# Two graph layers in one kernel: fold order at the turn from stage two to stage three changed, more places for late masks

## The chip, the cores and the metric

The kernel runs on one core of a Trainium2 chip. The metric is the device time of one execution in microseconds; the median of three runs before the change is 811.49 us (809.36 to 813.34).

## What is computed

`x` is 4096 x 128, `adj` a 4096 x 4096 matrix that is zero but for about a thousandth of its entries and the diagonal. Two layers follow each other, each added to its input and normalised:

```
out0 = adj @ (exp(-evals * t)[:, None] * (adj.T @ x))
x    = layernorm(x + out0)
Wh   = x @ W
e    = leaky_relu((Wh @ a[:128])[:, None] + (Wh @ a[128:])[None, :], 0.2)
e    = where(adj > 0 or diagonal, e, -9e15)
x    = layernorm(x + softmax(e, axis=1) @ Wh)
```

## The kernel before, in words

There are three stages, and a row of the attention matrix is a column of the kernel's tiles: a score tile has 128 of the 4096 neighbours on its partitions and 1024 rows (a chunk) along its free axis.

Stage one multiplies `adj.T @ x`, streaming `adj` from HBM. Stage two (to about 523 us) reads `adj` again in 8 groups `g` of 512 rows with 32 steps `k` each. TensorE transposes a block (L733) and multiplies it (L624, L630); ScalarE copies it out of PSUM; GpSimd (L518) and ScalarE (L920) turn it into an int8 mask, 1 where there is no edge; and SP writes the masks to `mask_dram` (L386 to L390), by quarters `s` of a group. A group's rows are finished while the next group runs (`finish_back`, `keep_dst`, `project`).

Stage three goes over 4 chunks `c` of 1024 rows with 32 tiles `t` each. For each tile VectorE or GpSimd makes scores (a **lift**, L1141 on VectorE with the shift in PSUM or, for the first 24 tiles of chunk 0, with `first_shift` in `turned`; L541 on GpSimd, after ScalarE's `bend`, L936). For each pair `j` of tiles GpSimd issues an accumulating DMA that adds the pair's mask, 1 MB in fp32, to the scores (`add_mask`, L544 to L549). It is issued only when both lifts are done, in the order of `j`, and GpSimd makes its own lift of the next pair ahead of it. ScalarE takes the exponential (L926) and TensorE multiplies with the values (`attend`, L764, four records per tile). Lifts of chunk `c + 1` can go ahead once the tile of chunk `c` has been used.

The shift is a bound on each row's scores. It comes from a **fold**: a running minimum over the neighbours' `minus_dst` plus mask (`take_nearest`, L1180 to L1206; L1193 into `nearest` while `n < IN_FIRST`, L1195 and L1200 into PSUM banks 2 and 3 afterwards). There are 64 fold tasks `(c, j)`, one for each chunk and pair, with two VectorE instructions each (`i` = 0, 1). Each needs its mask, 256 KB, loaded by SP (`load_pens`, L395 to L405). When the 16 tasks of a chunk are done, TensorE transposes the minimum (`turn_nearest`, L705), VectorE reduces it (`find_least`, L1147), TensorE spreads it (`spread_least`, L714), and VectorE makes the shift (`make_shift`, L1155 and L1159) and a copy of it in SBUF for GpSimd (`keep_shift`, L1176).

The order of the tasks is written out by hand: `BACK_TASKS` and `FOLD_STEPS` for stage two, `FIRST_TASKS` for the turn, `LATE_TASKS` and `LATE_STEPS` (steps of chunks 1 and 2, after that tile's lift) for the rest. Before the change, 34 tasks are in stage two, 6 at the turn and 24 late ones. A mask's buffer (`pen_place`) is one of eight: 0 and 1 are `pens`, 2, 3, 4 and 7 lie in `turned`, and 5 and 6 lie on the first quarter of `nearest`, that of chunk 0, which is free once chunk 0's minimum has been transposed. Places 2 and 3 lie where `first_shift` is and places 4 and 7 where `first_sum` is. A load waits for the fold that used its place before; in stage two `pens_wanted` works out after which quarter (steps 8s to 8s + 7) SP may issue it:

```python
free = user_before(n) is None or folded_at(user_before(n)) <= (g, KP * (s + 1) - 2)
if not free or (2 * c + 1) * SLOTS + j // (KP // 2) >= g * SLOTS + s or folded_at(n)[0] > g + 1:
    break
```

SP is one queue in program order. After stage two: the remaining loads of the turn with the write of the last x1 rows between them, the load of x1 group 0, then for each step of chunks 1 to 3 the loads of `LATE_STEPS`; at step (1, 12) stands the load of x1 group 1, which waits for `join_sums` (`sumT_ready`), and from (1, 26) on writes of result rows and further loads. VectorE's order at the turn (L1274 to L1302) is written out too.

Chunk 0 uses two shifts: `first_shift` for tiles 0 to 23, whose partial sum in PSUM banks 0 and 1 ScalarE copies to `first_sum` (L998, after the exponential of tile 28), and the final one for tiles 24 to 31. `scale_first_sum` (L1304 to L1307) multiplies the copy with the factor between the two; `join_sums` (L1256 to L1263) adds the second sum, when the last tile of chunk 0 is through, and so frees banks 2 and 3 for the late folds.

`HAND_PAIRS`, `HANDS` and `load_hand` are empty before the change: they issue nothing.

## Time and profile before

| | us |
|---|---|
| median of 3 runs | 811.49 |
| the profiled execution | 812.62 |
| its span in the trace | 810.9 |
| busy: TensorE, VectorE, ScalarE, GpSimd | 755.3, 645.9, 607.4, 414.4 |
| DMA moved | 246.05 MB, 303 GB/s on the mean |

A span is the time from the first to the last instruction; 1.7 us lie around it. All starts below are us from the start of the span. L12 is line 12 of the kernel. PE is TensorE, DVE is VectorE, ACT is ScalarE, POOL is GpSimd and SP is SyncE. "SPq" marks a DMA issued by SP; its duration is the time of issuing and not that of the transfer. q0 is the queue of the DMAs that GpSimd issues, q1 that of SP's. In the DMA share, 1.00 stands for all 16 engines having a packet in work; packets of two queues can overlap, so a little over 1 can be read.

### The profile page before, as it was taken

To read this page: it belongs to the slowest core of one execution; us is meant where nothing else is said; L and a number is where in the kernel's file an instruction comes from. 1 tells how busy PE (TensorE), PEld (TensorE's weight loads), DVE (VectorE), ACT (ScalarE), POOL (GpSimd) and SP (SyncE) were. 2 spreads that over 40 slices of the span, in tenths; PEclk is the share of its full clock that TensorE was granted. 3 is DMA by queue.
4 is the path that set the end of the run, shared out by engine and by line. 5 is a ranking of instruction groups with operands and counts; after the bars stand their busy time and mean duration, and the time that the engine had idled before them with its cause. 6 is when DMAs were issued, how large, how long until landed. Compare 5 with 4: busy or idle time off the path is not lost.

```text
span 810.9 us, 10818 instructions
## 1 busy us (share of the span) xinstructions
PE 755.3 (93%) x3350; PEld 518.4 (64%) x3350; DVE 645.9 (80%) x878; ACT 607.4 (75%) x903; POOL 414.4 (51%) x296
## 2 busy tenths in 40 slices
PE   4999999999999999999999999989888598999994
PEld 3788888888888888778886665545333253454441
DVE  4999999998765676779899968888689988989702
ACT  5788888887877878667776657868676787888584
POOL 1000000004676766668777568811966779679900
PEclk9999999999999999999999999999999989999998
DMA  8999999996889898879989885994999999999992
GB/s 329 416 415 417 415 417 416 415 411 260 275 289 304 285 317 276 293 272 323 340 288 334 280 293 145 270 274 116 265 306 301 273 298 296 293 291 285 288 284 73
DMA packets 100228, 246.05 MB, mean 303 GB/s; under 512 B 5810, under 2 KB 59220, under 8 KB 83796
## 3 DMA queue, kind: packets, MB, share of 16 engines
q1 hardware_dynamic: 90624, 178.28, 61.0%
q0 software_dynamic: 9216, 67.11, 30.4%
q8 instruction: 22, 0.36, 0.2%
q14 instruction: 26, 0.21, 0.1%
q10 hardware_dynamic: 340, 0.08, 0.0%
HBM read 174.15 MB, written 20.97 MB: 241 GB/s over the span
## 4 chain that ended last, share of the span: by engine, by line
PE 54%; DMA 14%; DVE 10%; issue 9%; POOL 8%; ACT 3%; SPq 1%; DVEq 0%; ACTq 0%; POOLq 0%
PE ps L588 21%; PE ps L630 10%; PE ps L764 8%; PE ps L733 8%; DMA mask_dram<-mask 7%; POOL mask L518 5%; DMA late_rows<-mask_dram 4%; PE ps L624 4%; DVE ps L1200 3%; DMA turned_pens<-mask_dram 2%; DVE nearest L1193 1%; PE ps L714 1%; POOL late_rows L541 1%; POOL late_rows L548 1%; DMA work<-in_adj 1%
## 5 line engine op out<-in xcount | busy, mean ns | idle before, releaser
L518 POOL TENSOR_SCALAR mask<-adjT_high 128x512 int8<-128x512 f32 x104 | 171.2, 1649 | 259.7 <-ACT adjT_high L954 249.5
L1042 DVE TENSOR_TENSOR adjT_low<-ps,adjT_high 128x512 fp32r<-128x512 f32 x200 | 133.7, 685 | 54.4 <-ACT adjT_high L954 53.7
L1042 DVE TENSOR_TENSOR split_low<-work,split_high 128x1024 fp32r<-128x1024 f32 x128 | 156.2, 1225 | 17.7 <-ACT split_high L836 6.8
L836 ACT ACTIVATE split_high<-work 128x1024 fp32r<-128x1024 f32 x128 | 135.4, 1061 | 35.1 <-PE ps L588 27.4
L733 PEld LDWEIGHTS ps<-ident,work 128*128 128x128 f32 x1024 | 126.9, 141 | 49.8 <-issue 26.5
L954 ACT ACTIVATE adjT_high<-ps 128x512 fp32r<-128x512 f32 x200 | 117.2, 597 | 48.9 <-PE ps L733 44.8
L733 PE MATMUL ps<-ident,work 128*128 128x128 f32 x1024 | 153.5, 273 | 0.0
L764 PE MATMUL ps<-work,values 128*128 128x512 f32 x256 | 116.9, 609 | 7.5 <-ACT work L926 7.5
L764 PE MATMUL ps<-late_rows,values 128*128 128x512 f32 x256 | 114.7, 600 | 5.1 <-ACT late_rows L926 4.9
L588 PE MATMUL ps<-split_high,adjT_high 128*128 128x512 f32 x256 | 100.8, 394 | 10.9 <-DVE split_low L1042 10.9
L588 PE MATMUL ps<-split_high,adjT_low 128*128 128x512 f32 x256 | 100.3, 392 | 0.0
L588 PE MATMUL ps<-split_low,adjT_high 128*128 128x512 f32 x256 | 100.3, 392 | 0.0
L630 PE MATMUL ps<-adjT_high,split_high 128*128 128x512 f32 x200 | 95.5, 477 | 5.0 <-DVE adjT_low L1042 4.7
L764 PEld LDWEIGHTS ps<-work,values 128*128 128x128 f32 x256 | 48.5, 194 | 67.6 <-issue 53.8
L764 PEld LDWEIGHTS ps<-late_rows,values 128*128 128x128 f32 x256 | 47.7, 192 | 67.4 <-issue 51.9
L926 ACT ACTIVATE work<-work,bias_dst 128x1024 f32<-128x1024 f32 x64 | 70.8, 1143 | 23.8 <-DMA work<-mask_dram 23.8
L926 ACT ACTIVATE late_rows<-late_rows,bias_dst 128x1024 f32<-128x1024 f32 x64 | 70.6, 1137 | 23.9 <-DMA late_rows<-mask_dram 23.9
L630 PE MATMUL ps<-adjT_low,split_high 128*128 128x512 f32 x200 | 78.8, 394 | 0.0
L630 PE MATMUL ps<-adjT_high,split_low 128*128 128x512 f32 x200 | 78.0, 390 | 0.0
L541 POOL TENSOR_TENSOR late_rows<-base_rows,late_rows 128x1024 f32<-128x1024 f32 x25 | 71.4, 2936 | 0.1
L541 POOL TENSOR_TENSOR work<-base_rows,work 128x1024 f32<-128x1024 f32 x22 | 63.0, 2949 | 7.6 <-DVE base_rows L1176 7.6
L920 ACT ACTIVATE mask<-adjT_high 128x512 int8<-128x512 f32 x96 | 60.0, 625 | 7.5 <-DMA mask_dram<-mask 7.5
(112 smaller groups left out, 1163.3 us busy)
## 6 DMA issues: line engine op xcount, KB each, us to landing
work<-in_adj SPq DMA_DIRECT2D x64, 1024.0 KB, 11.3
work<-in_adj SPq DMA_DIRECT2D x32, 2048.0 KB, 9.4
work<-mask_dram POOLq DMA_DIRECT2D x32, 1024.0 KB, 10.3
late_rows<-mask_dram POOLq DMA_DIRECT2D x32, 1024.0 KB, 8.8
mask_dram<-mask SPq DMA_DIRECT2D x64, 256.0 KB, 8.6
turned_pens<-mask_dram SPq DMA_DIRECT2D x34, 256.0 KB, 4.3
pens<-mask_dram SPq DMA_DIRECT2D x30, 256.0 KB, 5.1
x_rows<-in_x SPq DMA_DIRECT2D x32, 64.0 KB, 8.4
```

Source lines behind the costliest of these rows:

```text
L518: nc.gpsimd.tensor_scalar(mask[:, batch % MASKS, first:first + GW], turned_part(g, k), 0.0, None, ALU.is_le).then_inc(masks_pool, 1)
L541: nc.gpsimd.tensor_tensor(halves(score_tile(t)), base_rows[:, c % 2, :, :], halves(score_tile(t)), ALU.subtract).then_inc(lifted_pool, 1)
L588: mm = nc.tensor.matmul(ps[:, 2 * q + b, :], xs[:, s, :], adjs[:, cols], start=(first and s == 0 and n == 0), stop=(last and s == SLOTS - ...
L624: nc.tensor.matmul(ps[:, 4 + g % 2, :], filtered[:, m, :], adjT_whole[:, m % 4, :], start=(m == 0), stop=(m == TILES - 1)).then_inc(adjT_u ...
L630: mm = nc.tensor.matmul(ps[:, 4 + g % 2, :], ys[:, m, :], adjs, start=(m == 0 and n == 0), stop=(m == TILES - 1 and n == 2))
L733: mm = nc.tensor.transpose(ps[:, k % 4, u * P:(u + 1) * P], work[:, s, c:c + P], ident[:, :])
L764: mm = nc.tensor.matmul(ps[:, bank + b, :], values[:, t, :], score_tile(t)[:, b * GW:(b + 1) * GW], start=(t in starts), stop=(t in stops))
L836: nc.scalar.activation(piece_parts(q)[0], work[:, s, q * PIECE:(q + 1) * PIECE], ACT.Copy)\
L920: nc.scalar.activation(mask[:, batch % MASKS, first:first + GW], turned_part(g, k), ACT.Relu, bias=1.0, scale=-1.0 / TINY).then_inc(masks_ ...
L926: nc.scalar.activation(score_tile(t), score_tile(t), ACT.Exp, bias=bias_dst[:, t:t + 1], scale=-SCALE)\
L954: nc.scalar.activation(part[:, k % 4, :], ps[:, k % 4, :], ACT.Copy)\
L1042: return nc.vector.tensor_tensor(low, whole, high.bitcast(fp32), ALU.subtract)
```

## The change

- Tasks (2, 8) and (2, 9) are folded in group 7 of stage two, between (1, 11) and (0, 12), at steps 14, 17, 20 and 23. That leaves 22 late tasks: 11 in chunk 1 (six of chunk 2, five of chunk 3) and 11 in chunk 2.
- The turn's VectorE order: lifts 20 and 21 go ahead of `find_least(1)`, the sixth task of the turn goes behind `make_shift(0, 1)`, lifts 22 to 25 go ahead of `find_least(2)`. On TensorE the transposes of chunk 0's minimum go from behind tile 8 to behind tile 9, and the spreading from behind tile 10 to behind tile 12.
- `scale_first_sum` goes from behind tile 2 of chunk 1 to behind tile 6, `join_sums` from behind tile 6 to behind tile 8, and the first late fold from step 7 to step 9.
- The late loads go over six places, 5, 6, 0, 1, 2, 3, instead of 2, 3, 0, 1; so the wait for `factor_used` moves from the first late load to the fifth, and the first two wait for `nearest_turned` 2. SP's first batch of loads after stage two counts `IN_BACK + 4` instead of `IN_BACK + 2`.
- The empty hand-loaded pairs are deleted.

```diff
@@ -92,17 +87,17 @@
     def chunk_tasks(c, pairs):
         return [(c, j) for j in pairs]
 
-    THIRD = 8
+    THIRD = 10
     BACK_TASKS = {
         2: chunk_tasks(0, (0, 1)),
         3: chunk_tasks(0, (2, 3)),
         4: chunk_tasks(0, (4, 5)) + chunk_tasks(1, range(5)),
         5: chunk_tasks(1, (5,)) + chunk_tasks(0, (6, 7)) + chunk_tasks(1, (6, 7)),
-        6: chunk_tasks(0, (8, 9)) + chunk_tasks(1, (8, 9)) + chunk_tasks(2, range(THIRD)) + chunk_tasks(0, (10, 11)),
-        7: chunk_tasks(1, (10, 11)) + chunk_tasks(0, (12, 13)),
+        6: chunk_tasks(0, (8, 9)) + chunk_tasks(1, (8, 9)) + chunk_tasks(2, range(8)) + chunk_tasks(0, (10, 11)),
+        7: chunk_tasks(1, (10, 11)) + chunk_tasks(2, (8, 9)) + chunk_tasks(0, (12, 13)),
     }
     FIRST_TASKS = chunk_tasks(1, (12, 13)) + chunk_tasks(0, (14, 15)) + chunk_tasks(1, (14, 15))
-    LATE_TASKS = {1: chunk_tasks(2, range(THIRD, PAIRS)) + chunk_tasks(3, range(4)), 2: chunk_tasks(3, range(4, PAIRS))}
+    LATE_TASKS = {1: chunk_tasks(2, range(THIRD, PAIRS)) + chunk_tasks(3, range(5)), 2: chunk_tasks(3, range(5, PAIRS))}
     TASKS = [task for g in range(2, GROUPS) for task in BACK_TASKS[g]]         + FIRST_TASKS + LATE_TASKS[1] + LATE_TASKS[2]
     FOLD_STEPS = {
         2: (10, 14, 18, 22),
@@ -110,10 +105,10 @@
         4: tuple(range(4, 32, 2)),
         5: tuple(range(8, 28, 2)),
         6: tuple(range(0, 24)) + (27, 28, 29, 30),
-        7: (6, 7, 8, 11, 27, 28, 29, 30),
+        7: (6, 7, 8, 11, 14, 17, 20, 23, 27, 28, 29, 30),
     }
-    LATE_STEPS = {1: (7, 8, 9, 11, 12, 13, 15, 16, 18, 20, 22, 24),
-                  2: (0, 2, 4, 6, 8, 10, 12, 14, 16, 18, 20, 22)}
+    LATE_STEPS = {1: (9, 10, 11, 12, 13, 14, 15, 16, 18, 20, 22),
+                  2: (0, 2, 4, 6, 8, 10, 12, 14, 16, 18, 20)}
     IN_BACK = sum(len(BACK_TASKS[g]) for g in range(2, GROUPS))
     IN_FIRST = IN_BACK + len(FIRST_TASKS)
     IN_SIXTH = IN_BACK - len(BACK_TASKS[GROUPS - 1])
@@ -124,7 +119,7 @@
             return n % 5
         if n < IN_FIRST:
             return (0, 1, 4, 7)[(n - IN_SIXTH) % 4]
-        return (2, 3, 0, 1)[(n - IN_FIRST) % 4]
+        return (5, 6, 0, 1, 2, 3)[(n - IN_FIRST) % 6]
 
     def use_of_place(n):
 
@@ -400,17 +391,11 @@
                     sp.wait_ge(nearest_taken, 2 * (user_before(n) + 1))
                 elif pen_place(n) in (2, 3, 4, 7):
                     sp.wait_ge(setup_done, 1)
-                if n == IN_FIRST:
+                elif pen_place(n) in (5, 6):
+                    sp.wait_ge(nearest_turned, 2)
+                if n == IN_FIRST + 4:
                     sp.wait_ge(factor_used, 1)
                 sp.dma_start(pen_places[pen_place(n)], mask_dram[j, c, :, :, :]).then_inc(pens_in[pen_place(n)], 16)
...
 
             def load_x(g):
                 sp.dma_start(x_rows[:, :, :], rows_of_group(x, g)).then_inc(xg_in, 16)
@@ -454,7 +439,7 @@
                 sp.wait_ge(x1_ready, GROUPS + i + 1)
                 sp.dma_start(rows_of_group(out, i), x1_rows[:, i % 2, :, :]).then_inc(y_out[i % 2], 16)
 
-            n = load_many_pens(max(IN_BACK + 2 - n, 0))
+            n = load_many_pens(max(IN_BACK + 4 - n, 0))
             sp.wait_ge(x1_ready, GROUPS)
             sp.dma_start(rows_of_group(x1_dram, GROUPS - 1), x1_rows[:, (GROUPS - 1) % 2, :, :])\
                 .then_inc(x1_out[(GROUPS - 1) % 2], 16)
@@ -462,12 +447,8 @@
             for i in range(2):
                 sp.wait_ge(x1_out[i], 16 * GROUPS // 2)
             load_x1(0)
...
                     if t in LATE_STEPS.get(c, ()):
                         n = load_many_pens(1)
                     if (c, t) == (1, 12):
@@ -786,10 +767,10 @@
                             project_values(GROUPS - 1)
                         if t == 7:
                             project_src(GROUPS - 1)
-                        if t == 8:
+                        if t == 9:
                             pe.wait_ge(src_ready, GROUPS)
                             turn_nearest(0, 1)
-                        if t == 10:
+                        if t == 12:
                             spread_least(1)
                         if t == 16:
                             pe.wait_ge(shift_made, 2)
@@ -1281,23 +1262,22 @@
             keep_dst(GROUPS - 1)
             take_both(n + 2)
             take_both(n + 3)
-            lifts(18, 19)
+            lifts(18, 19, 20, 21)
             for b in range(2):
                 find_least(1, b)
             take_both(n + 4)
-            take_both(n + 5)
-            n += len(FIRST_TASKS)
             dve.wait_ge(sumT_ready, GROUPS)
             for b in range(MASKS):
                 dve.wait_ge(mask_out[b], GROUPS * SLOTS // MASKS * 32)
             make_shift(0, 1)
-            lifts(20, 21)
+            take_both(n + 5)
+            n += len(FIRST_TASKS)
+            lifts(22, 23, 24, 25)
             for b in range(2):
                 find_least(2, b)
-            lifts(22, 23)
             keep_shift(0)
             nc.vector.tensor_tensor(first_shift, first_shift, shift, ALU.subtract).then_inc(shift_change, 1)
-            lifts(24, 25, 26, 28, 30)
+            lifts(26, 28, 30)
             make_shift(1, 2)
             keep_shift(1)
 
@@ -1311,9 +1291,9 @@
                 for t in range(TILES):
                     if t not in POOL_TILES[c]:
                         lift(c, t)
-                    if c == 1 and t == 2:
+                    if c == 1 and t == 6:
                         scale_first_sum()
-                    if c == 1 and t == 6:
+                    if c == 1 and t == 8:
                         join_sums()
                     if t == 14 and c < JOINED:
                         finish = finish_attention(2 * c - 2)
```

## Rows read from the trace of the kernel before

**Rows 1.** The page, DMA share in 40 slices of 20.3 us each, in tenths.

```profile
DMA  8999999996889898879989885994999999999992
```

**Rows 2.** Stretches: length, busy us (instructions) by engine, PEclk, DMA share, GB/s.

```profile
545.00:570.00 25.00, 24.84 (x94) 14.06 (x95) 20.96 (x23) 20.99 (x21) 4.94 (x4) 1.00 0.46 124
625.00:635.00 10.00, 8.32 (x22) 3.32 (x20) 9.57 (x16) 8.46 (x15) 7.16 (x6) 1.00 0.87 237
645.00:650.00 5.00, 0.32 (x1) 0.32 (x2) 5.00 (x6) 3.75 (x11) 5.00 (x4) 0.62 0.99 267
700.00:720.00 20.00, 16.97 (x54) 8.93 (x53) 17.02 (x29) 17.31 (x28) 17.15 (x12) 0.91 1.03 285
770.00:790.00 20.00, 20.00 (x48) 8.74 (x46) 0.00 (x0) 16.32 (x27) 0.00 (x0) 1.00 1.04 285
```

**Rows 3.** The chain of waits, its last long piece: start, us, what.

```profile
766.09 26.29 DMA late_rows<-mask_dram
```

**Rows 4.** Timeline of TensorE: start, us, line, operation, count, [idle before <- releaser].

```profile
649.68 3.66 PE L714 MATMUL ps<-ident,least 128*128 128x128 f32 x16 [6.12 <-DVE least L1147]
...
711.20 1.94 PE L705 MATMUL ps<-ident,nearest 128*128 128x128 f32 x8 [3.03 <-DVE nearest L1197]
...
793.60 5.60 PE L764 MATMUL ps<-late_rows,values 128*128 128x512 f32 x12 [1.22 <-ACT late_rows L926]
```

**Rows 5.** DMA queues from 571 to 792 us: packets, MB, share.

```profile
q0 software_dynamic: 7534, 54.78, 90.5%
q1 hardware_dynamic: 9315, 9.21, 12.5%
```

**Rows 6.** Timeline of VectorE.

```profile
508.37 5.22 DVE L1141 SCALAR_TENSOR_TENSOR work<-slope_src,slope_dst,turned 128x1024 f32<-128x1024 f32 x4 [5.15 <-PE ps L733]
...
524.42 0.69 DVE L1113 TENSOR_TENSOR x_rows<-ps,x_rows 128x512 f32<-128x512 f32 x1 [1.56 <-PE ps L637]
...
538.08 2.70 DVE L1193 SCALAR_TENSOR_TENSOR nearest<-turned_pens,minus_dst,nearest 128x1024 f32<-128x1024 int8 x2 [1.05 <-DMA turned_pens<-mask_dram]
542.30 2.70 DVE L1193 SCALAR_TENSOR_TENSOR nearest<-turned_pens,minus_dst,nearest 128x1024 f32<-128x1024 int8 x2 [1.52 <-DMA turned_pens<-mask_dram]
...
587.95 3.85 DVE L1307 TENSOR_TENSOR turned<-turned 128x1024 f32<-128x1024 f32 x1 [7.10 <-ACT turned L998]
...
597.46 1.29 DVE L1195 TENSOR_SCALAR ps<-turned_pens,minus_dst 128x1024 f32<-128x1024 int8 x1 [1.23 <-DMA turned_pens<-mask_dram]
```

**Rows 7.** Timeline of SP: DMA issues.

```profile
524.87 0.99 SPq L405 DMA_DIRECT2D turned_pens<-mask_dram  x2
530.23 0.37 SPq L459 DMA_DIRECT2D x_dram<-x_rows  x1
...
591.89 0.80 SPq L405 DMA_DIRECT2D turned_pens<-mask_dram  x2
```

**Rows 8.** DMA queues from 529 to 534 us, and one transfer issued then (us to landing).

```profile
q0 software_dynamic: 173, 1.29, 93.2%
q1 hardware_dynamic: 283, 0.14, 12.3%
...
x_dram<-x_rows SPq DMA_DIRECT2D x1, 256.0 KB, 15.6
```

**Rows 9.** Groups of VectorE, 523 us to the end: busy, mean ns, idle before.

```profile
L1141 DVE SCALAR_TENSOR_TENSOR late_rows<-slope_src,slope_dst,ps 128x1024 f32<-128x1024 f32 x31 | 38.3, 1270 | 0.0
...
L1155 DVE SCALAR_TENSOR_TENSOR base_rows<-ps,slope_src 128x512 f32<-128x512 f32 x8 | 5.5, 689 | 6.1 <-PE ps L714 6.0
...
L1147 DVE TENSOR_REDUCE least<-ps 128x4 f32<-128x512 f32 x8 | 5.3, 683 | 3.6 <-PE ps L705 3.6
```

**Rows 10.** Timeline of GpSimd.

```profile
567.62 2.37 POOL L541 TENSOR_TENSOR late_rows<-base_rows,late_rows 128x1024 f32<-128x1024 f32 x1
571.27 0.88 POOL L548 DMA_DIRECT2D late_rows<-mask_dram  x1 [1.29 <-DVE late_rows L1141]
...
629.89 0.88 POOL L548 DMA_DIRECT2D late_rows<-mask_dram  x1 [2.84 <-DVE late_rows L1141]
```

More of the change, by code:

```diff
@@ L72, in build @@
     JOINED = CHUNKS - 1
-    HAND_PAIRS = {0: (), 1: (), 2: (), 3: ()}
-    def others(c, wanted):
-        return tuple(t for t in range(TILES) if t // 2 not in HAND_PAIRS[c] and wanted(t))
     POOL_TILES = {
         0: (27, 29, 31),
-        1: others(1, lambda t: t % 2 == 1),
-        2: others(2, lambda t: t % 2 == 1),
-        3: others(3, lambda t: t % 5 in (2, 4)),
+        1: tuple(t for t in range(TILES) if t % 2 == 1),
+        2: tuple(t for t in range(TILES) if t % 2 == 1),
+        3: tuple(t for t in range(TILES) if t % 5 in (2, 4)),
     }
@@ L153, in pens_wanted @@
         return n
-    HANDS = [(c, j) for c in range(CHUNKS) for j in HAND_PAIRS[c]]
-    HAND_PLACES = (5, 6)
     def lifts_by(engine, c, t):
@@ L350, in build @@
         lifted_pool = sem("lifted_pool")
-        hand_masked = sem("hand_masked")
         left_attended = sem("left_attended")
@@ L402, in load_pens @@
                     sp.wait_ge(setup_done, 1)
-                if n == IN_FIRST:
+                elif pen_place(n) in (5, 6):
+                    sp.wait_ge(nearest_turned, 2)
+                if n == IN_FIRST + 4:
                     sp.wait_ge(factor_used, 1)
                 sp.dma_start(pen_places[pen_place(n)], mask_dram[j, c, :, :, :]).then_inc(pens_in[pen_place(n)], 16)
-            def load_hand(h):
-                c, j = HANDS[h]
-                if h < len(HAND_PLACES):
-                    sp.wait_ge(nearest_turned, 2)
-                else:
-                    sp.wait_ge(hand_masked, 2 * (h - len(HAND_PLACES) + 1))
-                sp.dma_start(pen_places[HAND_PLACES[h % 2]], mask_dram[j, c, :, :, :]).then_inc(hand_in[h % 2], 16)
             def load_x(g):
@@ L464, in _ @@
             load_x1(0)
-            h = 0
             for c in range(1, CHUNKS):
                 for t in range(TILES):
-                    if t % 2 == 0 and t // 2 in HAND_PAIRS[c]:
-                        load_hand(h)
-                        h += 1
                     if t in LATE_STEPS.get(c, ()):
```

## The prediction

> **What bounds the kernel now.** I read the page's forty slices first, then the busy time by stretches, the DMA queues, the chain of waits, and the timelines of SP, VectorE, GpSimd and TensorE. The slices [rows 1] show two halves: in the first the DMA digits are 8 or 9 but for one; in the attention stage they fall twice (slices 25 and 28 from the left) and are then 9 to the last slice but one. The stretches [rows 2] say it in numbers: share 0.46 of the DMA engines between 545 and 570 us, 1.04 where they carry almost nothing but accumulating mask adds (770 to 790 us, 285 GB/s), and almost that everywhere from 571 us on. Full load is thus 1.04, and the idle time left is 0.17/1.04 of 10 us = 1.6 us at 625 to 635, 0.2 us at 645 to 650 and 0.2 us at 700 to 720. The chain that ends last confirms it [rows 3]: the last add is issued at 766.09 and needs 26.29 us to land, behind the adds queued ahead of it, and TensorE then waits 1.22 us for the exponential of that tile at 793.60 [rows 4]. From there 17 us of tail follow, which the change does not touch. So **the end is set by when the DMA queue becomes full for good and by how much it must still carry**; VectorE, which paces the adds of chunk 1 by its lifts, sets the first.
>
> Price of a load of a fold mask (256 KB) in the full stretch [rows 5]: q0's 54.78 MB of adds cost 192 us at 285 GB/s; 221 us less those less the 2 us idle above leave 27 us for q1's 9.21 MB, 2.9 us per MB, so 0.76 us per load. Bounds: 0 (if it only filled gaps) and 0.92 us (0.262 MB at 285 GB/s).
>
> **Part 1: two more folds in stage two.** Tasks (2, 8) and (2, 9) give four VectorE instructions of 1.3 us (two took 2.70 us [rows 6]), 1.2 us apart with nothing to wait for, at steps 14, 17, 20 and 23 of group 7. Three fall into the 5.15 us that VectorE waits for TensorE ahead of 508.37 [rows 6]; the fourth comes after lift 9 and shifts lifts 10 and 11, keep_dst and the next folds by 1.2 us, which the 1.56 us wait ahead of 524.42 [rows 6] takes up. Cost 0; at worst, with that cover gone, 1.2 us. The POOL masks beside them may stretch, but none is last there.
>
> But the places move. Their loads take the slots at the end of group 6 in which (0, 12) and (0, 13) were loaded; these take the slots of (1, 12) and (1, 13); (1, 12) goes to quarter 2 of group 7, behind that quarter's mask write, in time; (1, 13), whose place 7 is free only from step 23, goes to quarter 3, behind the last mask writes, as first of three loads where two stood at 524.87 [rows 7]. Now the stretch 529 to 534 [rows 8]: q0 has 173 packets with 1.29 MB, q1 283 packets with 0.14 MB. While adds are in flight, what SP issues crawls, and VectorE waited for both loads of 524.87: until 538.08 and 542.30 [rows 6]. The third transfer in that queue, the write of x1 rows of 530.23, landed after 15.6 us, at 545.8 [rows 7, 8]. So after the change (1, 13) lands at 538.1, (0, 14) at 542.3, (0, 15) at 545.8. VectorE takes (1, 13) ahead of keep_dst, at 538.1 where it had nothing to wait for, and ends (0, 15) at 548.6 instead of 544.9: **3.7 us later**. project_src and the exponentials behind it on ScalarE wait 2 us longer for keep_dst; tiles 8 and 9 are ready by then.
>
> **Part 2: the new order behind it.** From 548.6: lifts 18 to 21 (4.8), find_least (1.2), (1, 14) (2.7), make_shift (4 x 0.69, 2.7), (1, 15) (2.7), lifts 22 to 25 (4.8), find_least (1.2), keep_shift (1.2) = 21.3, to 569.9 (kinds in [rows 6, 9], where a start follows the last one's in some 0.08 us less than its length). TensorE's transposes (now after tiles 9 and 12) are ready each time, so the 3.6 us for which find_least waited on them [rows 9] go. Before, keep_shift was done for GpSimd's lift of 567.62 [rows 10]. GpSimd's order is lift 27, add 12: the lift starts at 569.9, 2.4 us, and add 12 is issued at 572.3 where it was 571.27: **+1.0 us**. Adds 10 and 11 come earlier, but into time in which the DMA engines were idle. VectorE's lifts of chunk 1 begin at 578.4, as before. Bounds of this term: -2.4 us (if the three loads land early enough that (0, 15) is not late, the whole list ends 3.4 us sooner) and +4.7 us (rival 3).
>
> **Part 3: scaling and joining later.** The scaling waited 7.10 us for ScalarE's copy and took 3.85 us [rows 6], beside GpSimd lifts. Now lifts 4 and 6 go ahead of it, so adds 2 to 5 of chunk 1 are issued 2 to 6 us earlier. The wait shrinks to about 5.5 us; whether the scaling then takes 3.85 us or the 1.2 of other row-wide instructions does not count, since VectorE next waits for the join, and the join waits for TensorE's last tile of chunk 0, which hangs on adds 12 to 15 and is 1.0 us later: it ended at 597.46 - 1.23 = 596.2 [rows 6], and now ends at 597.2. (The Trainium skill's GPSIMD Engine Reference, section 8, Key points, says that the two engines contend for SBUF when a VectorE instruction has two SBUF inputs. By that rule the scaling, again among GpSimd's lifts, stays near 3.85 us.) The first late fold needs no DMA wait any more. VectorE is then 0.3 us earlier with one lift more done (1.2): **a lead of 1.5 us**. As the number of late folds ahead of lifts 16 to 24 is the same in both orders, it is still 1.5 us at lift 18, the one that releases add 9 (629.89, GpSimd 2.84 us idle for it [rows 10]); from lift 26 on, a fold less, it is 4.2 us.
>
> **Part 4: six places.** Four loads go ahead of factor_used: they waited until 591.89 [rows 7], now they are issued at 550 us, into idle DMA time; two tasks went to stage two. Of 24 loads in the full stretch 18 remain, 4.6 us less to carry. But before add 9 that relief is worth nothing: there VectorE paces the adds. After add 9, 11 loads remain instead of 12: -0.8 us. SP's added wait, for nearest_turned (549.7), stands ahead of the first late load; behind it are late loads and the load of x1 group 1, which waits for the join anyway, and VectorE wants the first only at 597. Its wait for factor_used now stands ahead of the fifth late load, wanted at 608.
>
> **Sum** at the last landing: -1.5 (lead at add 9) -0.8 (one load) -0.4 (idle of 645 to 650 and of 700 to 720, covered by the lead of 4.2) = -2.7 us. The demand alone (+1.0 - 4.6 - up to 2) would give -3.6 to -5.6: the pace of VectorE binds first. The profiled execution took 812.62 us with a span of 810.9; it becomes 809.9. It lay 1.1 us above the median of 811.49, so the forecast is 808.8.
>
> **Rivals.** (1) The late pens are not late: q1 gets more in its gaps than I take, (0, 15) is there by 542.3. Then the chunk starts 3.4 us sooner: -6.1, 805.4. For it: q1 moved unevenly; against: it was the third transfer of that queue that landed at 545.8. (2) The DMA share is high only because adds queue, and VectorE and TensorE are the bound: TensorE's 6.12 us wait for least at 649.68 shrinks by the 4.2 us lead, the slow 3.66 us group behind it (clock 0.62 at 645 to 650 [rows 2], so mostly the lower level of 1.2 GHz, after some 6 us idle) is quick again (-1.9), the 3.03 us wait at 711.20 for the last late fold goes, and with it 1 us of slow clock, and the 1.22 of 793.60 [rows 4]: -11.3, 800.2. Against: 285 GB/s without a break to 790. (3) Slower: the three loads crawl behind the adds in flight, and (0, 15), last of them, has one add more served ahead of it, 1.05 MB at 285 GB/s [rows 2] or 3.7 us: it lands at 549.5, everything behind it is 3.7 us later, and the sum becomes +1.0: 812.5. It decides from 548.5 on, where the sum is zero. The Trainium skill's DMA: Bandwidth & Descriptors (Queues, rings and completion order) has each DMA engine go round-robin between queues by whole packets, which speaks against this change: small packets get one turn for each big one, and [rows 8] agree (7.5 KB against 0.5 KB a packet). By that rule the time is this rival's. I hold it less likely because the x1 write of 545.8 had the same 1.3 MB of SP's queue up to its end that (0, 15) will have. That the change does nothing in effect is excluded: loads and folds do move.
>
> **Chances.** Forecast 0.52, rival 1 0.18, rival 2 0.12, rival 3 0.18. A measurement of this kernel can tell about 0.5% (4.1 us) from no change. The forecast's own spread of 2.5 us puts 0.28 of it beyond -4.1; with most of rival 1 and all of rival 2 that makes faster 0.42. Of rival 3 and the forecast's upper end 0.15 lie beyond +4.1 (also if the extra folds stretch GpSimd's last masks). The rest, 0.43, is within. The range runs from 803 (below rival 1) to 813.5 (just above rival 3), leaving out rival 2 and the tail of rival 3.
>
> **What would show it.** Right: VectorE waits for pens at (1, 13) to (0, 15), the latter until about 546; add 12 near 572; the first late fold near 597 with no DMA wait; the issue of add 9 of chunk 1 near 628; DMA share 1.04 to about 789; the last add landing 2 to 4 us sooner. Wrong: no wait at (0, 15), or a wait past 548; a gap in the DMA share after 650; TensorE waiting for anything but the last add.

## The result and the profile after

The median after the change is 821.1 us (820.9 to 823.55, 3 runs) against 811.49 before: a ratio of 1.0129, 95% interval 1.0079 to 1.0178. The kernel is 1.3% slower, above the forecast range of 803 to 813.5 us. The profiled execution took 821.1 us with a span of 819.3, 8.4 us longer than the span before.

The page's DMA share, against [rows 1]: the two falls are still there, though shallower (slices 24 and 25 read 7 and 28 reads 5, where 25 read 5 and 28 read 4), and after them slices 29 and 31 read 8 and 7 where they were 9, so full load begins with the 32nd, from 635 us.

```profile
DMA  8999999997879987979898977985897999999992
```

The stretches, with the columns of [rows 2]:

```profile
545.00:570.00 25.00, 21.30 (x67) 11.03 (x68) 23.27 (x26) 19.21 (x20) 1.71 (x2) 0.85 0.59 172
625.00:635.00 10.00, 9.96 (x24) 4.20 (x23) 9.70 (x15) 6.46 (x6) 4.47 (x4) 0.88 0.45 126
645.00:650.00 5.00, 3.94 (x16) 2.27 (x17) 4.87 (x11) 3.01 (x3) 3.71 (x3) 1.00 1.08 305
700.00:720.00 20.00, 19.05 (x53) 8.55 (x52) 19.57 (x37) 17.90 (x23) 17.15 (x12) 1.00 1.05 286
770.00:790.00 20.00, 19.72 (x47) 7.93 (x46) 2.79 (x15) 13.03 (x18) 2.48 (x3) 1.00 1.05 287
```

From 645 us on the DMA engines are as full as before. What is lost is lost ahead of that: the share at 625 to 635 is 0.45 where it was 0.87. The chain of waits ends as in [rows 3], on the last adds:

```profile
768.83 32.02 DMA late_rows<-mask_dram
802.08 5.60 PE ps L745 x12
```

TensorE's last wait of 1.22 us stood at 793.60 [rows 4] and one of 1.23 us now stands at 802.08, 8.5 us later. VectorE's timeline, against [rows 6] (L1174 and L1176 are the folds, L1122 the lift, L1287 the scaling, L1243 the join; the line numbers are those of the changed kernel, 19 or 20 fewer than before):

```profile
521.35 2.87 DVE L1122 SCALAR_TENSOR_TENSOR work<-slope_src,slope_dst,turned 128x1024 f32<-128x1024 f32 x2
524.24 0.69 DVE L1094 TENSOR_TENSOR x_rows<-ps,x_rows 128x512 f32<-128x512 f32 x1
...
545.58 2.70 DVE L1174 SCALAR_TENSOR_TENSOR nearest<-turned_pens,minus_dst,nearest 128x1024 f32<-128x1024 int8 x2 [11.63 <-DMA turned_pens<-mask_dram]
...
548.65 5.54 DVE L1174 SCALAR_TENSOR_TENSOR nearest<-pens,minus_dst,nearest 128x1024 f32<-128x1024 int8 x4
...
593.18 11.71 DVE L1287 TENSOR_TENSOR turned<-turned 128x1024 f32<-128x1024 f32 x1 [4.38 <-ACT turned L979]
604.82 1.27 DVE L1122 SCALAR_TENSOR_TENSOR work<-slope_src,slope_dst,ps 128x1024 f32<-128x1024 f32 x1
606.01 0.68 DVE L1243 TENSOR_TENSOR sumT<-ps,turned 128x512 f32<-128x512 f32 x1
606.72 0.69 DVE L1243 TENSOR_TENSOR turned<-ps,turned 128x512 f32<-128x512 f32 x1
607.55 1.29 DVE L1176 TENSOR_SCALAR ps<-nearest_pens,minus_dst 128x1024 f32<-128x1024 int8 x1
```

There are two losses. VectorE waits 11.63 us for mask (1, 13), the first of the three loads, and then folds (0, 14) and (0, 15), four instructions, without a wait. (0, 15) ends at 548.65 + 5.5 = 554.1 us. And the scaling takes 11.71 us where it took 3.85. GpSimd, against [rows 10] (L510 opens the diagonal in the last masks, L529 issues an add, L522 is its lift):

```profile
522.85 2.01 POOL L510 TENSOR_SCALAR_AFFINE_SELECT mask<-mask 128x128 int8<-128x128 int8 x4
524.81 1.80 POOL L529 DMA_DIRECT2D work<-mask_dram  x2
...
575.58 2.36 POOL L522 TENSOR_TENSOR late_rows<-base_rows,late_rows 128x1024 f32<-128x1024 f32 x1 [3.71 <-DVE base_rows L1157]
577.90 0.86 POOL L529 DMA_DIRECT2D late_rows<-mask_dram  x1
...
599.53 4.27 POOL L522 TENSOR_TENSOR work<-base_rows,work 128x1024 f32<-128x1024 f32 x1
606.38 0.89 POOL L529 DMA_DIRECT2D work<-mask_dram  x1 [2.58 <-DVE work L1122]
...
638.64 0.89 POOL L529 DMA_DIRECT2D late_rows<-mask_dram  x1 [1.57 <-DVE late_rows L1122]
```

Three things are to be seen. The diagonal opening takes 2.01 us; before, it stood at 522.74 and took 1.03. SP's last mask writes wait for it (`diagonal_open`), the three loads stand behind those writes in SP's program, and adds 5 and 6 stand behind the opening in GpSimd's. So all of them come 1.1 us later. Add 12 of chunk 0 is issued at 577.90 (571.27 before). GpSimd's last lift ends at 599.53 + 4.27 = 603.80, and the scaling, which had begun 10.6 us earlier, ends 1.1 us after that. Add 9 of chunk 1 stands at 638.64, 8.75 us later than in [rows 10], and so the end is 8.5 us later.

That an opening can take 2 us was to be seen in the kernel before. Each of the 8 groups has one (L529 in the line numbers of that kernel). Six took 1.02 or 1.03 us, as this one in the first group, beside VectorE instructions that read one operand from PSUM:

```profile
200.05 1.87 DVE L1042 TENSOR_TENSOR adjT_low<-ps,adjT_high 128x512 fp32r<-128x512 f32 x3
200.27 1.03 POOL L529 TENSOR_SCALAR_AFFINE_SELECT mask<-mask 128x128 int8<-128x128 int8 x4
```

Two took 2.01 and 1.94 us, both beside a fold, which reads two row-wide operands from SBUF; the first of them:

```profile
379.77 1.38 DVE L1193 SCALAR_TENSOR_TENSOR nearest<-turned_pens,minus_dst,nearest 128x1024 f32<-128x1024 int8 x1
379.78 2.01 POOL L529 TENSOR_SCALAR_AFFINE_SELECT mask<-mask 128x128 int8<-128x128 int8 x4
```

SP's issues, against [rows 7]: mask writes, three loads of the turn, and the first four late loads, which wait for nearest_turned.

```profile
524.96 0.91 SPq L381 DMA_DIRECT2D mask_dram<-mask  x2
525.97 0.50 SPq L398 DMA_DIRECT2D turned_pens<-mask_dram  x1
526.56 1.95 SPq L398 DMA_DIRECT2D pens<-mask_dram  x2
...
555.96 0.80 SPq L398 DMA_DIRECT2D nearest_pens<-mask_dram  x2
556.85 0.86 SPq L398 DMA_DIRECT2D pens<-mask_dram  x2
```

### The profile page after: what moved, and what is told of

It is laid out like the page before. It is cut to its first block and busy times, and to the rows that moved or that the text cites. A ratio compares the mean times of both kernels' runs of the same rounds, so it can differ in the third digit from the quotient of the medians.

```text
span 819.3 us, 10818 instructions
## 1 busy us (share of the span) xinstructions
PE 760.3 (93%) x3350; PEld 516.0 (63%) x3350; DVE 653.4 (80%) x878; ACT 606.8 (74%) x903; POOL 408.4 (50%) x296
## 5 line engine op out<-in xcount | busy, mean ns | idle before, releaser
L499 POOL TENSOR_SCALAR mask<-adjT_high 128x512 int8<-128x512 f32 x104 | 166.1, 1598 | 266.8 <-ACT adjT_high L935 248.0
L745 PE MATMUL ps<-work,values 128*128 128x512 f32 x256 | 119.2, 614 | 7.8 <-ACT work L907 7.8
L745 PE MATMUL ps<-late_rows,values 128*128 128x512 f32 x256 | 117.6, 611 | 8.0 <-ACT late_rows L907 7.9
L569 PE MATMUL ps<-split_high,adjT_high 128*128 128x512 f32 x256 | 100.5, 393 | 10.6 <-DVE split_low L1023 10.6
L1174 DVE SCALAR_TENSOR_TENSOR nearest<-turned_pens,minus_dst,nearest 128x1024 f32<-128x1024 int8 x48 | 65.3, 1361 | 13.8 <-DMA turned_pens<-mask_dram 11.6
L522 POOL TENSOR_TENSOR late_rows<-base_rows,late_rows 128x1024 f32<-128x1024 f32 x25 | 71.9, 2959 | 3.7 <-DVE base_rows L1157 3.7
```

Source lines behind the costliest of these rows:

```text
L499: nc.gpsimd.tensor_scalar(mask[:, batch % MASKS, first:first + GW], turned_part(g, k), 0.0, None, ALU.is_le).then_inc(masks_pool, 1)
L522: nc.gpsimd.tensor_tensor(halves(score_tile(t)), base_rows[:, c % 2, :, :], halves(score_tile(t)), ALU.subtract).then_inc(lifted_pool, 1)
L569: mm = nc.tensor.matmul(ps[:, 2 * q + b, :], xs[:, s, :], adjs[:, cols], start=(first and s == 0 and n == 0), stop=(last and s == SLOTS - ...
L745: mm = nc.tensor.matmul(ps[:, bank + b, :], values[:, t, :], score_tile(t)[:, b * GW:(b + 1) * GW], start=(t in starts), stop=(t in stops))
L1174: taken = nc.vector.scalar_tensor_tensor(rows, pen, here, rows, ALU.add, ALU.min)
```

## The experiments

Two theories stood after this. **Theory S**: the scaling behind tile 6 is starved by GpSimd's lifts. **Theory P**: the extra folds lengthen VectorE's stage-two list, this stretches the opening, and the microsecond lost there makes the loads of the turn crawl behind the adds. The rival to both is that the new task order or the six places cost by themselves. All ratios are to the kernel before, measured beside it on the same chip. Four chips were used (e1 to e4, e5 to e8, e9 to e11, e12), so kernels of different groups are compared through their ratios.

| kernel | ratio, 95% interval | last opening starts | add 9 of chunk 1 | **turn**: between the two | TensorE's last wait ends | add 9 to there |
|---|---|---|---|---|---|---|
| before | 1 | 522.74 | 629.89 | 107.1 | 793.60 | 163.7 |
| after | 1.0129, 1.0079 to 1.0178 | 522.85 | 638.64 | 115.8 | 802.08 | 163.4 |
| e1 | 1.0092, 1.0051 to 1.0134 | 522.66 | 635.45 | 112.8 | 799.20 | 163.8 |
| e2 | 1.0053, 1.0027 to 1.0078 | 519.14 | 631.49 | 112.4 | 795.01 | 163.5 |
| e3 | 1.0043, 1.0020 to 1.0066 | 521.74 | 630.82 | 109.1 | 794.29 | 163.5 |
| e4 | 1.0135, 1.0108 to 1.0163 | 519.91 | 637.68 | 117.8 | 801.40 | 163.7 |
| e5 | 0.9941, 0.9924 to 0.9958 | 522.16 | 623.49 | 101.3 | 786.85 | 163.4 |
| e6 | 0.9999, 0.9973 to 1.0026 | 521.88 | 628.96 | 107.1 | 793.00 | 164.0 |
| e7 | 1.0003, 0.9973 to 1.0032 | 520.71 | 626.16 | 105.4 | 790.37 | 164.2 |
| e8 | 1.0114, 1.0075 to 1.0154 | 521.51 | 635.55 | 114.0 | 798.98 | 163.4 |
| e9 | 0.9920, 0.9889 to 0.9951 | 522.96 | 623.38 | 100.4 | 787.12 | 163.7 |
| e10 | 1.0029, 1.0002 to 1.0056 | 523.30 | 631.37 | 108.1 | 795.50 | 164.1 |
| e11 | 1.0048, 1.0019 to 1.0076 | 521.85 | 627.84 | 106.0 | 791.92 | 164.1 |
| e12 | 0.9930, 0.9906 to 0.9955 | 522.09 | 622.62 | 100.5 | 786.04 | 163.4 |

Two things are to be seen. From add 9 of chunk 1 to TensorE's last wait it is 163.4 to 164.2 us in all fourteen kernels: what the change costs or gives is decided ahead of add 9. And the last opening on GpSimd starts anywhere between 519.1 and 523.3 us, in kernels that differ in little or nothing up to there, so the absolute times of two profiled executions can differ by some us that no edit made. The column **turn** takes this out: 107.1 us before, 115.8 after. It is read below for the size of single terms, the ratios of the medians for the verdicts. Each turn is of one execution. Against the kernel before, the two agree within 2.4 us for every kernel but e11, whose turn is 1.2 us shorter while its median is 0.5% longer.

**e1: the kernel after, mask (1, 13) loaded a quarter of a group earlier.**

```diff
-        7: (6, 7, 8, 11, 14, 17, 20, 23, 27, 28, 29, 30),
+        7: (6, 7, 8, 11, 14, 17, 20, 22, 27, 28, 29, 30),
```

> The changed kernel with one number different: the last fold of task (2, 9) in group 7 stands at step 22 instead of 23, so its place is free one step earlier and SP may load (1, 13) in quarter 2, ahead of the last mask writes. Theory 1 (what SP queues behind the last mask writes gets through only when the adds pause, and that one late load costs 5 to 7 us of the loss): VectorE waits for no pen at (1, 13), for (0, 14) until 538 to 540, and ends (0, 15) between 545 and 549 instead of 554.1; add 12 of chunk 0 is issued at 569 to 573 instead of 577.9; the scaling still takes 10 us or more; time 814 to 817 beside 821.1 of the changed kernel. Rival A (the late load is absorbed before the DMA queue is full for good): the waits go the same way, but the time stays at 820 to 822.

818.18 us. (1, 13) was folded without a wait; (0, 14) waited 5.89 us until 542.53 and (0, 15) ended at 548.5, the very time forecast. The opening stayed at 2.01 us and the scaling took 11.56. The turn is 3.0 us shorter. (0, 14) landed later than expected, add 12 of chunk 0 came at 574.69, and the time missed the expected 814 to 817. So the position of one load is a small part of the loss, 0.4% with intervals that overlap.

**e2: the kernel after, scaling back behind tile 2. e3: both edits.**

```diff
-                    if c == 1 and t == 6:
+                    if c == 1 and t == 2:
                         scale_first_sum()
```

> The changed kernel with the scaling of the partial sum back behind tile 2 of chunk 1, ahead of lifts 4 and 6; the join stays behind tile 8. Theory 2 (the scaling, with both operands in SBUF, is held up as long as GpSimd has lifts to do without a pause; lifts 4 and 6 ahead of it let GpSimd go on, so the mixing itself made it 11.71 us): GpSimd stops for lift 4, the scaling takes 1.2 to 4 us instead of 11.71, the first late fold is at 600 to 603 instead of 607.6, time 814 to 818. Rival B (its length comes from the DMA traffic or ScalarE at that moment, not from GpSimd's lifts): it still takes about 12 us, the first late fold is at 608 or later, time 821 or more.

> Both edits together. If theories 1 and 2 name the two losses and they add up, the time is 806 to 811, at or below the 811.5 of the kernel before; if only one of the two losses counts, or they cover each other, it is 814 or more.

e2 took 815.7 us, e3 815.26. The scaling took 4.91 and 5.02 us, and the first late fold came at 600.38 and 599.71, not 607.55. By the turn, e2 gains 3.4 us and e3 6.7, which is e1's gain and e2's together; by the medians e2 gains 0.8% and e3 hardly more, with intervals of 0.5% around each. Theory S holds for a part of the loss. Both kernels still lose to the one before. The expectation of e3 missed: the two losses add up, but without them the turn is still 1.9 us longer than before, where the rest of the change was to shorten it. Something else costs, and the opening, 2.01 us in both kernels, is the candidate.

**e4: the kernel after, the scaling takes its operand from PSUM, ScalarE's copy is left out and TensorE waits for the scaling.**

```diff
-                nc.vector.tensor_tensor(first_sum, first_sum, first_shift, ALU.mult).then_inc(factor_used, 1)
+                nc.vector.tensor_tensor(first_sum, ps[:, 0:2, :], first_shift, ALU.mult).then_inc(factor_used, 1)
```

> The changed kernel with the scaling at its new place, behind tile 6, but reading the partial sum straight from PSUM banks 0 and 1, so that only one operand is in SBUF; ScalarE's copy to SBUF is left out, and TensorE starts chunk 1 after the scaling. The output is the same. Theory 2: it takes 1.2 to 1.6 us though GpSimd's lifts go on beside it; the join then waits for TensorE's last tile of chunk 0, the first late fold is at 601 to 604, time 814 to 818. Rival B: it takes many us here too, time 821 or more.

821.98 us, no faster than the kernel after (its turn is 2.0 us longer). VectorE's timeline:

```profile
585.86 1.22 DVE L1282 TENSOR_TENSOR turned<-ps,turned 128x1024 f32<-128x1024 f32 x1
...
619.87 2.71 DVE L1175 SCALAR_TENSOR_TENSOR ps<-turned_pens,minus_dst,ps 128x1024 f32<-128x1024 int8 x2 [8.17 <-DMA turned_pens<-mask_dram]
```

The mechanism of S is confirmed, 1.22 us beside the same GpSimd lifts. The expected time was missed: the fifth late load, issued at 598.91 behind the load of x1, is now what VectorE waits for, 8.17 us. As I read it, the lifts no longer pause for the scaling, so neither do the adds, and that load crawls among them: from issue to landing it took 21.0 us. e6 (e5 with this edit) and e7 (the kernel before with it) point the same way.

> The same, with the scaling behind tile 2 reading the partial sum from PSUM and ScalarE's copy left out. The output is the same. If theories 2 and 3 hold: the scaling takes 1.2 us and waits for nothing, the first late fold hangs on TensorE's last tile of chunk 0 alone (592 to 596), time 803 to 809, below the kernel before. If the DMA queue is full for good by then and its demand alone sets the end: the same time as the run without this edit, within 1.5 us.

> The kernel before, with nothing but the scaling read from PSUM, behind tile 2 where it was. Theory 2: 1.2 us instead of 3.85 and no 7.10 us wait; lifts 4 and 6 follow at once. Since the join waits for TensorE's last tile anyway (596.2 before), the first late fold moves by 1 us at most, time 809 to 812. If more adds early in chunk 1 are worth something by themselves: 806 to 808.

They took 812.55 and 812.1 us: scaling 1.23 and 1.22 us, then waits for a late mask of 7.75 and 1.61 us. In e6 the fifth late load took 20.5 us to land, in e5 7.4. e6 missed its 803 to 809 us and is 0.6% slower than e5; e7 is as fast as the kernel before. A cheaper scaling alone is worth nothing here.

**e8: the kernel before, with the scaling alone behind tile 6.**

```diff
-                    if c == 1 and t == 2:
+                    if c == 1 and t == 6:
                         scale_first_sum()
```

> The kernel before, with nothing but the scaling moved from behind tile 2 to behind tile 6 (the join right behind it). Theory 2: GpSimd has the lifts it needs and goes on without a pause, so the scaling takes 8 us or more instead of 3.85; the first late fold is at 602 to 605 instead of 597.5, time 815 to 819. Rival B: the length stays near 4 us, the first late fold within 1 us of 597.5, time 811 to 813.

819.57 us. GpSimd's last lift of the row and VectorE's scaling:

```profile
591.07 4.29 POOL L541 TENSOR_TENSOR work<-base_rows,work 128x1024 f32<-128x1024 f32 x1
607.29 0.88 POOL L548 DMA_DIRECT2D work<-mask_dram  x1 [11.92 <-DVE work L1141]
```

```profile
586.23 10.23 DVE L1307 TENSOR_TENSOR turned<-turned 128x1024 f32<-128x1024 f32 x1 [4.80 <-ACT turned L998]
...
603.10 1.29 DVE L1195 TENSOR_SCALAR ps<-turned_pens,minus_dst 128x1024 f32<-128x1024 int8 x1 [5.02 <-DMA turned_pens<-mask_dram]
```

Without anything else of the change the scaling takes 10.23 us. It ends at 596.46, 1.1 us after the end of GpSimd's last lift at 595.36, as in the kernel after (603.80 and 604.89). Here the first late load waits for the scaling too, which adds the 5.02 us. The turn is 6.9 us longer, the price of both together.

**e5: the kernel after, without the two extra folds (12 late folds in each chunk again), scaling behind tile 2.** The order of the turn, the join behind tile 8, the later steps of the first late folds and the six places stay.

```diff
-    THIRD = 10
+    THIRD = 8
...
-        7: (6, 7, 8, 11, 14, 17, 20, 23, 27, 28, 29, 30),
+        7: (6, 7, 8, 11, 27, 28, 29, 30),
...
-                    if c == 1 and t == 6:
+                    if c == 1 and t == 2:
                         scale_first_sum()
```

> The changed kernel without its two more folds in stage two (tasks, steps and counts as before the change, 12 late folds in each chunk), and with the scaling back behind tile 2. What is left of the change is the new order at the turn, the later join and the six places. Theory 3 (the extra folds keep VectorE reading two SBUF operands until GpSimd opens the diagonal, which then takes 2.01 us instead of 1.03; adds 5 and 6 of chunk 0 go out 1.1 us later, the pause between them and add 7 is gone, and SP's loads get through only at 543 to 546): here the opening takes 1.0 us, both pen waits end by 538 to 543 as before the change, VectorE's lifts of chunk 1 begin at 574 to 577 instead of 584.0, time 806 to 811. Rival C (the late landing comes from the places or SP's order, or by chance): the pens land at 544 or later here too, lifts of chunk 1 begin at 579 or later, time 813 or more.

807.11 us, faster than the kernel before. The opening takes 1.04 us, (0, 14) is folded at 536.54 without a wait, (0, 15) waits 1.43 us, and the first late fold comes at 592.39. Against e2 the extra folds, at their late steps and with (1, 13) loaded last, cost 1.1%, 9 us (11.0 by the turn).

**e11: e5 with the late loads in four places again**, the first waiting for the scaling.

```diff
-        return (5, 6, 0, 1, 2, 3)[(n - IN_FIRST) % 6]
+        return (2, 3, 0, 1)[(n - IN_FIRST) % 4]
...
-                if n == IN_FIRST + 4:
+                if n == IN_FIRST:
```

> The kernel of e5 with the late loads back in four places (2, 3, 0, 1), so that the first late load waits for the scaling again. If the six places carry e5's gain over the kernel before, the time goes to 810 to 813, with a wait of VectorE for a mask at one of the first late folds; if they do nothing there, since the first late folds come behind the join, it stays at 806 to 808 and the gain lies in the order of the turn.

814.75 us. The stage-two turn is that of e5 to 0.3 us, and nothing waits at the first four late folds; the wait stands at the fifth task, whose load had to be issued behind the first fold, into full queues:

```profile
609.53 2.71 DVE L1181 SCALAR_TENSOR_TENSOR ps<-turned_pens,minus_dst,ps 128x1024 f32<-128x1024 int8 x2 [4.33 <-DMA turned_pens<-mask_dram]
```

In e5 that task stood at 605.68 with no wait. The six places are worth 1.1% here by the medians, 8.7 us, and 4.7 us by the turn. The rival that they cost something fell. But e11 is above the expected 810 to 813 us and 0.5% slower than the kernel before, with a turn 1.2 us shorter. So whether the new order with the later join gives or costs something by itself is not settled; only its sum with the six places is (e5).

**e9: the kernel after with both extra folds, but their four instructions one to three steps earlier, and the scaling behind tile 2.**

```diff
-        7: (6, 7, 8, 11, 14, 17, 20, 23, 27, 28, 29, 30),
+        7: (6, 7, 8, 11, 13, 14, 17, 20, 27, 28, 29, 30),
```

> The kernel after with both extra folds kept, but their four instructions at steps 13, 14, 17 and 20 of group 7 instead of 14, 17, 20 and 23, and the scaling behind tile 2. Theory (the extra folds cost by making VectorE end its stage-two list late, beside the last diagonal opening on GpSimd): with three steps more between the last extra instruction and step 27, VectorE catches up, the opening takes 1.0 to 1.1 us, adds 5 and 6 are issued near 523.2, masks 14 and 15 of chunk 0 are there by 542, and the time is 802 to 809, at or below the 807 of the kernel without the extra folds. Rival (the extra folds cost by themselves, as 5.2 us more of VectorE work that nothing absorbs): the opening stays at 2.0 us and the time at 813 to 817.

805.92 us, faster than the kernel before and 2.1% under the kernel after. GpSimd, then VectorE:

```profile
522.96 1.03 POOL L510 TENSOR_SCALAR_AFFINE_SELECT mask<-mask 128x128 int8<-128x128 int8 x4
523.94 1.79 POOL L529 DMA_DIRECT2D work<-mask_dram  x2
```

```profile
537.26 2.70 DVE L1174 SCALAR_TENSOR_TENSOR nearest<-pens,minus_dst,nearest 128x1024 f32<-128x1024 int8 x2
540.21 2.70 DVE L1174 SCALAR_TENSOR_TENSOR nearest<-pens,minus_dst,nearest 128x1024 f32<-128x1024 int8 x2 [0.24 <-DMA pens<-mask_dram]
...
583.27 3.97 DVE L1287 TENSOR_TENSOR turned<-turned 128x1024 f32<-128x1024 f32 x1 [7.96 <-ACT turned L979]
```

The same folds in the same stage cost nothing when VectorE has caught up before the opening. The rival that they cost by their own length fell. The difference to e3, which also has (1, 13) early and the scaling behind tile 2, is the steps of the extra folds, and with them the length of the opening: 1.2%, 10 us (8.7 by the turn). One thing moves along: (2, 8) frees its place earlier, so (1, 12) is loaded a quarter earlier, at 505.26 instead of 511.98. Neither kernel waits for it, and in both the loads of that time had landed before the last opening (a median of 7.4 us after issue in e3, 8.9 in e9), so SP's queue starts the turn alike.

**e10: e5 with the last group's opening made twice on GpSimd.** Nothing else changes.

```diff
+                if g == GROUPS - 1:
+                    opened.then_inc(opened_once, 1)
+                    pool.wait_ge(opened_once, 1)
+                    for u in range(G):
...
                 opened.then_inc(diagonal_open, 1)
```

> The kernel of e5 (without the extra folds, scaling behind tile 2) with the last group's diagonal opening made twice on GpSimd, which delays adds 5 and 6 by 1.0 to 1.3 us and changes nothing on VectorE. Theory (a late opening alone shuts the pause between the adds in which the loads of the turn go through): the loads of masks 14 and 15 of chunk 0 land 3 us later or more, VectorE waits at them, and the time is 811 to 816 against 807.1. Rival (the opening is only a companion; what costs is VectorE's own work): the time stays within 1.5 us of e5, 806 to 809.

814.36 us, 0.9% over e5:

```profile
523.30 1.03 POOL L511 TENSOR_SCALAR_AFFINE_SELECT mask<-mask 128x128 int8<-128x128 int8 x4
524.40 1.02 POOL L519 TENSOR_SCALAR_AFFINE_SELECT mask<-mask 128x128 int8<-128x128 int8 x4
525.38 1.79 POOL L538 DMA_DIRECT2D work<-mask_dram  x2
```

```profile
544.39 5.53 DVE L1183 SCALAR_TENSOR_TENSOR nearest<-turned_pens,minus_dst,nearest 128x1024 f32<-128x1024 int8 x4 [6.80 <-DMA turned_pens<-mask_dram]
```

One microsecond on GpSimd costs 7 us (6.7 by the turn). Theory P holds as far as the opening; but the opening delays two things, GpSimd's adds 5 and 6 and SP's mask writes and loads.

**e12: e5 with the same four GpSimd instructions, on bytes that nothing uses, behind the release of the mask writes and ahead of adds 5 and 6.** So only the adds are late.

```diff
                 opened.then_inc(diagonal_open, 1)
+                if g == GROUPS - 1:
+                    for u in range(G):
+                        block = idle[:, u * P:(u + 1) * P]
...
```

> The kernel of e5 with four more diagonal openings on GpSimd, on 512 bytes per partition that nothing uses, issued behind the real opening and ahead of adds 5 and 6: adds 5 and 6 come 1 us later, as in e10, but the last mask writes and the loads of masks 14 and 15 of chunk 0 are issued on time, as in e5. If what shuts the pause is that adds 5 and 6 start late while adds 7 and 8 do not, the loads land as late as in e10 (544) and the time is 811 to 816. If what counts is that SP's own mask writes and loads are issued late, the loads land near 541 and the time is 806 to 809.

805.07 us, as fast as e5. Adds 5 and 6 stand at 524.04 (523.14 in e5), and VectorE folds (0, 14) and (0, 15) without any wait:

```profile
536.48 5.54 DVE L1183 SCALAR_TENSOR_TENSOR nearest<-turned_pens,minus_dst,nearest 128x1024 f32<-128x1024 int8 x4
```

The DMA queues tell why, first from 524 to 529 us, then from 534 to 539 (packets, MB, share). e12:

```profile
q1 hardware_dynamic: 1224, 0.84, 59.1%
q0 software_dynamic: 57, 0.47, 37.3%
...
q0 software_dynamic: 177, 1.32, 96.0%
q1 hardware_dynamic: 151, 0.08, 7.5%
```

The kernel after, the same two stretches:

```profile
q0 software_dynamic: 63, 0.51, 45.2%
q1 hardware_dynamic: 561, 0.28, 20.9%
...
q0 software_dynamic: 166, 1.23, 89.9%
q1 hardware_dynamic: 240, 0.16, 12.6%
```

In e12 SP's queue moves 0.84 MB ahead of the late adds, and needs no gap later. The kernel before moved 0.29 MB there and 0.55 MB in the second stretch, where the adds left a gap (q0 0.96 MB). The kernel after has neither the start nor the gap. The other kernels fall into the same two kinds. In the 5 us from 11.3 us behind the start of the last opening, SP's queue moved 0.55 to 0.64 MB in the seven with adds and loads on time (before, e5 to e9, e11), and 0.10 to 0.28 MB in the six with both late (after, e1 to e4, e10). The part of Theory P that late adds alone do the harm fell.

## Why the prediction was wrong, point by point

- **What bounds the kernel** held: the last add ends the chain, and the end moves with add 9 of chunk 1 (+8.75 and +8.5 us). The 0.8 and 0.4 us that were to be gained behind add 9 (one load fewer, idle time at 645 to 650 and 700 to 720) did not show: 163.7 us from there before and 163.4 after, in a spread of 163.4 to 164.2. Rival 2 fell with this: TensorE's 6.1 us wait for `least` shrank to 3.5 and its 3.0 us wait for the last late fold went, and the end stayed where it was against add 9.
- **Part 1, "The POOL masks beside them may stretch, but none is last there": the step that failed first.** The cost of the folds on VectorE was as forecast, absorbed by the wait of 1.56 us (its row work starts at 524.24, before at 524.42 [rows 6]). But the opening on GpSimd was last there: SP's mask writes and loads and the adds all hang on it. Beside VectorE's instructions it took 2.01 us. I priced that 1 us at nothing on the path; e10 prices it at 6.7 us, e3 against e9 at 8.7.
- **Part 1, the landing times.** (1, 13) was to land at 538.1 and (0, 15) at 545.8; (1, 13) was waited for until 545.58, so (0, 15) ended at 554.1, not 548.6, and `keep_dst` came at 548.20 where it had been at 536.66. Rival 1, early landings, fell too. I had carried the three landings over from a trace in which the adds left a gap at 534 to 539; that gap is not a property of the queue. Rival 3 named the kind of loss, a crawl behind the adds, but put it at (0, 15) and at 3.7 us, and its mechanism, one add more in front, is not what the runs show. By the Trainium skill's DMA: Bandwidth & Descriptors (Queues, rings and completion order) engines take turns between queues by packet; the trace agrees in kind, 0.16 MB in 240 packets of q1 beside 1.23 MB in 166 of q0 at 534 to 539.
- **Part 2** held: the 21.3 us from (0, 15) to keep_shift were 21.5 (554.1 to 575.58). Add 12 came at 577.90 for 572.3 because the list began 5.5 us late.
- **Part 3, "does not count, since VectorE next waits for the join": failed.** It needed a scaling of a few us; it took 11.71, and the join at 606.01 waited for nothing. In e4, where the scaling took 1.22 us, the join was done at 598.4. The size is the second failure: I read 3.85 us [rows 6] as the price of the instruction beside GpSimd's lifts, where it was the time until GpSimd ran out of lifts. With lifts 4 and 6 ahead of it, GpSimd had two more lifts to do, six in place of four from 578.9 or 585.5 us on. The Trainium skill's GPSIMD Engine Reference (section 8, Key points) has the two engines contend when a VectorE instruction has two SBUF inputs; the runs agree, 11.71 us with two, 1.22 with one in PSUM. My "stays near 3.85" took from it that contention was there, and not how long it lasts.
- **Part 4** was too small in the other direction. I priced the four loads that go ahead at nothing before add 9 (the 0.8 us were for one load fewer behind it) and had the end of the 1.23 us wait inside the lead of part 3. e5 against e11 shows 4.7 us by the turn and 8.7 by the medians; the trace has it at the fifth late load, which I had not looked at. In the kernel after, this gain covers part of the losses.
- **The sum** was -2.7 us at the last landing, -1.5 of it at add 9. Measured were +8.5 at TensorE's last wait and +8.6 at add 9 by the turn. The turns of six kernels split the latter: -1.2 from before to e11 (order of the turn, join behind tile 8), -4.7 to e5 (six places), -0.9 to e9 (extra folds at steps that disturb nothing), then +8.7 to e3 (their late steps, longer opening), +3.7 to e1 (scaling behind tile 6), +3.0 to the kernel after ((1, 13) loaded last). By the medians the same six steps are +3.9, -8.7, -1.7, +10.0, +4.0 and +3.0 us. So the first figure has no sure sign and the second no sure size, and the third is within the noise. The last three come out much alike by both, but of the medians only the fourth is clear of the noise; e10 (6.7 by the turn) and e2 (3.4) repeat the fourth and the fifth within 2 us, and the sixth rests on e1.

What stays open: why a load issued with the adds gets through in the gap of one kernel and not in another is told by the bytes of each queue only; a kernel in which SP's loads alone are late, with adds 5 and 6 on time, was not tried. That the longer opening comes from VectorE's instructions beside it rests on the five kernels with late extra folds (after, e1 to e4: 2.01 us) against the nine without (1.03 or 1.04 us), and on the openings of earlier groups in the kernel before, and not on a test of that instruction alone.

## What to carry to other kernels

Before a move of work is priced at nothing, look at what every engine does at the point where another engine's release hangs on it: a microsecond on GpSimd cost seven at the end. A transfer's landing time read from a trace holds only with the gaps of that trace; ask what makes the gap, and give loads a place early enough that none is needed. Keep VectorE instructions with two SBUF operands out of an unbroken row of GpSimd instructions, and note that VectorE's own work put ahead of them is what lets that row go on.

## What the runs showed of the hardware

- The scaling on VectorE with both operands in SBUF made no headway visible in the traces while GpSimd's lifts followed each other without a break: it ended 1.1 us after the last of them in all eleven kernels that have it so (before: 590.71 and 591.80), whether it had begun 2.8 or 10.6 us ahead of that end. With one operand in PSUM it took 1.22 us beside the same lifts. VectorE's lifts and folds with PSUM as an operand kept their 1.27 to 1.29 us.
- The four GpSimd instructions of a diagonal opening took 1.03 us alone or beside VectorE instructions with one operand in PSUM, and 1.94 to 2.01 us beside lifts or folds from SBUF.
- 256 KB loads of SP's queue needed up to 20 us beside adds without a gap (issued from 525.97, waited for until 545.58), and 6.7 us when they were ahead of the adds (e12, where the queue moved 0.84 MB of mask writes and loads in 5 us).
